# Layer norms from batch-norm statistics, with ScalarE normalising the raw rows

**Profile.** One profiled execution on the slowest core, in us unless ns is written; L12 is line 12 of the kernel. 1 busy time (PEld: TensorE's weight loads), 2 busy tenths in 40 slices (PEclk: granted clock), 3 DMA queues, 4 the chain that ended last, 5 costly groups with the idle time before them and its releaser, 6 DMA issues.

```text
span 719.5 us, 20438 instructions
## 1 busy us (share of the span) xinstructions
PE 600.1 (83%) x5361; PEld 369.3 (51%) x5361; DVE 486.5 (68%) x1712; ACT 412.2 (57%) x934; POOL 454.4 (63%) x418
## 2 busy tenths in 40 slices
PE   2898778788888888863069999999999999999991
PEld 0465555555555555552035555555555555555550
DVE  3488778777776878764127767776776767676772
ACT  1678666677756777653026655655565556555660
POOL 1111666666665767657746767676776777677676
PEclk9999999999978999975569999999999999999996
DMA  9500000010000100001223444344344444444342
GB/s 339 225 10 10 24 24 24 24 29 27 22 22 17 29 22 23 28 24 31 70 37 43 50 49 45 41 50 49 41 44 50 48 43 42 51 48 43 42 50 15
DMA packets 84338, 34.26 MB, mean 48 GB/s; under 512 B 80718, under 2 KB 81230, under 8 KB 83790
## 3 DMA queue, kind: packets, MB, share of 16 engines
q0 software_dynamic: 27792, 10.16, 15.1%
q1 hardware_dynamic: 56510, 23.68, 12.9%
HBM read 20.21 MB, written 13.41 MB: 47 GB/s over the span
## 4 chain that ended last, share of the span: by engine, by line
PE 46%; issue 5%; SPq 2%; DMA 1%; POOLq 0%; POOL 0%; another core or an unknown queue 0%; ACT 0%; DVE 0%; DVEq 0%; ACTq 0%
PE bank L549 24%; PE bank L563 14%; PE bank L531 3%; PE bank L554 2%; PE bank L573 1%; PE bank L550 1%; SPq L341 1%; DMA out<-y_out,token 1%; SPq L342 1%; POOLq L97 0%; POOL out L1165 0%; DMA xin<-expert_rows 0%; PE bank L493 0%; PE bank L555 0%
## 5 line engine op out<-in xcount | busy, mean ns | idle before, releaser
L1165 POOL DMA_INDIRECT out<-y_out,token x161 | 250.0, 1553 | 105.7 <-DVE y_out L1028 65.5
L1101 POOL DMA_INDIRECT expert_rows<-rows,slot_u x144 | 147.0, 1021 | 70.6 <-issue 38.2
L549 PE MATMUL bank<-xs,w_sb 64*128 64x384 f32 x510 | 180.8, 499 | 2.4 <-issue 1.7
L550 PE MATMUL bank<-xs,w_sb 64*128 64x384 f32 x510 | 181.0, 500 | 0.0
L1062 DVE TENSOR_TENSOR hid<-gate_h,bank 128x384 f32<-128x384 f32 x255 | 141.2, 554 | 32.6 <-ACT gate_h L706 18.1
L706 ACT ACTIVATE gate_h<-bank 128x384 f32<-128x384 f32 x255 | 125.3, 492 | 55.7 <-PE bank L550 45.8
L549 PEld LDWEIGHTS bank<-xs,w_sb 64*128 64x128 f32 x510 | 92.6, 189 | 85.0 <-issue 35.7
L563 PE MATMUL bank<-hid,w_sb 128*64 128x384 f32 x612 | 110.0, 495 | 0.0
L550 PEld LDWEIGHTS bank<-xs,w_sb 64*128 64x128 f32 x510 | 92.6, 189 | 0.0
L715 ACT ACTIVATE y_odd<-bank 64x384 f32<-64x384 f32 x51 | 24.8, 487 | 84.9 <-PE bank L563 84.9
L415 PE MATMUL bank<-v_bd,pt 128*64 128x18 f32 x1152 | 48.5, 215 | 28.9 <-ACT pt L620 27.9
(11 more groups left out here) (128 smaller groups left out, 988.1 us busy)
## 6 DMA issues: line engine op xcount, KB each, us to landing
xin<-expert_rows SPq DMA_DIRECT2D x51, 99.0 KB
xin<-expert_rows SPq DMA_DIRECT2D x51, 96.0 KB
w_sb<-w SPq DMA_DIRECT2D x1, 3072.0 KB, 23.2
out<-y_out,token POOLq DMA_INDIRECT x161
out<-res_all SPq DMA_DIRECT2D x18, 128.0 KB
expert_rows<-rows,slot_u POOLq DMA_INDIRECT x144
x_all<-x_win SPq DMA_DIRECT2D x1, 1664.0 KB, 9.8
res_all<-x_res SPq DMA_DIRECT2D x1, 1664.0 KB, 13.3
```

Of the source, the lines that this page charges most:

```text
L549: pe.matmul(ps_h[c % RING], w13_sb[0:C, e, c, :], xs[0:C, :], start=True, stop=True)
L550: pe.matmul(ps_g[c % RING], w13_sb[C:2 * C, e, c, :], xs[C:2 * C, :], start=True, stop=True).then_inc(s_h, 1)
L1101: pool.indirect_dma_start(rows_dram, bass.IndirectOffsetOnAxis(ap=slot_u[:, spar, i // 2, i % 2:i % 2 + 1], axis=0), rows[:, spar, i // 2, ...
L1165: pool.indirect_dma_start(out, bass.IndirectOffsetOnAxis(ap=token[:, c:c + 1], axis=0), y_out[:, c, :], None, compute_op=ALU.add).then_inc ...
```

**Old kernel.**

| what | value |
| --- | --- |
| median of the runs | 716.76 us |
| profiled execution, its own time / its span | 721.37 us / 719.5 us |
| TensorE (PE) busy over the span | 600.1 us (83%) |
| VectorE (DVE) busy | 486.5 us (68%) |
| ScalarE (ACT) busy | 412.2 us (57%) |
| GpSimd (POOL) busy | 454.4 us (63%) |
| 150 to 290 us, eight bodies: PE / DVE / ACT / POOL busy | 119.91 / 106.54 / 95.56 / 92.75 us of 140 |
| same stretch, mean granted TensorE clock | 0.91 |

**Task.**

```python
def _ln(v, eps):                       # eps 1e-6 for the first norm, 1e-5 for the second
    m = jnp.mean(v, axis=-1, keepdims=True)
    s = jnp.var(v, axis=-1, keepdims=True)
    return (v - m) / jnp.sqrt(s + eps)

# x: (4, 48, 48, 64) float32, 9216 tokens of 64 channels
x = x + attention(_ln(x, 1e-6))        # 8 heads of 8 in dilated 8x8 windows, rope, mask, projection
t = x.reshape(4, 2304, 64)
t = t + moe(_ln(t, 1e-5))              # 8 experts, top 2, hidden size 682, SiLU gate
```

**Patch.** Both norms take their statistics from `bn_stats` and `bn_aggr`, one instruction of each for each tile of 64 channels (eight per norm and group), instead of reductions over the whole group. There is no centred copy any more: VectorE computes `-mean * rstd` (`shift`), and ScalarE applies `Identity(x * rstd + shift)` to the raw rows in `x_all` and `res_all`, tile by tile as before. GpSimd's `center` is gone. GpSimd's root of the first norm stays behind the second pair of scatters. In the order of VectorE's body the second norm's shift stands in the next body, behind `att`. The second norm's functions, left out below, are those of the first with `res_all` and `EPS_T`; the old ones were a sum, a mean, a centring (on VectorE), squares, their sum and a variance.

```diff
-        ln1_sum = sb("ln1_sum", [P, G])
-        ln1_mean = sb("ln1_mean", [P, G])
-        ln1_c = sb("ln1_c", [P, G, C])
-        ln1_sq = sb("ln1_sq", [P, G, C])
-        ln1_var = sb("ln1_var", [P, G])
+        ln1_parts = sb("ln1_parts", [P, G, 6])
+        ln1_stats = sb("ln1_stats", [P, G, 2])
+        ln1_shift = sb("ln1_shift", [P, G])
...
+        def tile_of(tg, g):
+
+            if isinstance(tg, int):
+                return bass.ds(tg + g, 1)
+            return bass.ds(nc.s_assert_within(tg + g, g, TILES - G + g, skip_runtime_bounds_check_because="the loops step through whole groups"), 1)
...
             def normalize1(tg):
 
+                after(act, s1shift, tg, -(G - 1))
                 after(act, s1rstd, tg, -(G - 1))
-                after(act, s1c, tg, -(G - 1))
                 after(act, s_xt, tg, 1)
+                hold(act)
                 for g in range(G):
-                    mm = act.activation(xn[:, g, :, :], ln1_c[:, g, :].unsqueeze(1).to_broadcast([P, 2, C]), ACT.Copy, scale=ln1_rstd[:, g:g + 1])
+                    mm = act.activation(xn[:, g, :, :], x_all[:, tile_of(tg, g), :].to_broadcast([P, 2, C]), ACT.Identity,
+                                        bias=ln1_shift[:, g:g + 1], scale=ln1_rstd[:, g:g + 1])
                 mm.then_inc(s1xn, G)
 
             def normalize2(tg):
 
+                after(act, s2shift, tg, -(G - 1))
                 after(act, s2rstd, tg, -(G - 1))
-                after(act, s2c, tg, -(G - 1))
                 after(act, s_x2t, tg, 1)
                 after(act, s_rows, tg, 1)
+                hold(act)
                 for g in range(G):
-                    mm = act.activation(xn2[:, g, :], ln2_c[:, g, :], ACT.Copy, scale=ln2_rstd[:, g:g + 1])
+                    mm = act.activation(xn2[:, g, :], res_all[:, tile_of(tg, g), :].rearrange("p a c -> p (a c)"), ACT.Identity,
+                                        bias=ln2_shift[:, g:g + 1], scale=ln2_rstd[:, g:g + 1])
                 mm.then_inc(s2xn, G)
...
-            def ln1_total(tg):
-                after(dve, s1mean, tg, 1)
-                dve.reduce_sum(ln1_sum[:], x_all[:, tiles_of(tg), :], AX).then_inc(s1sum, G)
-
-            def ln1_average(tg):
-                after(dve, s1sum, tg, -(G - 1))
-                after(dve, s1c, tg, 1)
-                dve.tensor_scalar(ln1_mean[:], ln1_sum[:], 1.0 / C, None, ALU.mult).then_inc(s1mean, G)
-
-            def ln1_center_squares(tg):
-                after(dve, s1c, tg, -(G - 1))
-                after(dve, s1var, tg, 1)
-                dve.tensor_tensor(ln1_sq[:], ln1_c[:], ln1_c[:], ALU.mult).then_inc(s1sq, G)
-
-            def ln1_squares(tg):
-                after(dve, s1sq, tg, -(G - 1))
-                dve.reduce_sum(ln1_var[:], ln1_sq[:], AX).then_inc(s1var, G)
+            def ln1_parts_of(tg):
+                after(dve, s1stats, tg, 1)
+                hold(dve)
+                for g in range(G):
+                    mm = dve.bn_stats(ln1_parts[:, g, :], x_all[:, tile_of(tg, g), :].rearrange("p a c -> p (a c)"))
+                mm.then_inc(s1parts, G)
+
+            def ln1_statistics(tg):
+                after(dve, s1parts, tg, -(G - 1))
+                after(dve, s1shift, tg, 1)
+                hold(dve)
+                for g in range(G):
+                    mm = dve.bn_aggr(ln1_stats[:, g, :], ln1_parts[:, g, :])
+                mm.then_inc(s1stats, G)
 
             def ln1_variance(tg):
-                after(dve, s1var, tg, -(G - 1))
+                after(dve, s1stats, tg, -(G - 1))
                 after(dve, s1rstd, tg, 1)
-                dve.tensor_scalar(ln1_vare[:], ln1_var[:], 1.0 / C, EPS_C, ALU.mult, ALU.add).then_inc(s1vare, G)
-
...
             dve.wait_ge(x_in, 16)
-            ln1_total(0)
-            ln1_average(0)
+            ln1_parts_of(0)
+            ln1_statistics(0)
+            ln1_variance(0)
             dve.wait_ge(c_in, 16)
             dve.wait_ge(w_in, 16)
             for w in range(2):
                 for g in range(G):
                     mm = dve.tensor_copy(v_bd[:, g, w, :, 16:18], v_mask.unsqueeze(1).to_broadcast([P, 4, 2]))
             mm.then_inc(init_s, 1)
-            ln1_center_squares(0)
-            ln1_squares(0)
-            ln1_variance(0)
+            ln1_shifts(0)
             dve.wait_ge(init_s, 2)
...
                 if ok(new):
-                    ln1_total(new)
+                    ln1_parts_of(new)
                 if ok(out_g):
                     after(dve, s_pv, out_g, -(G - 1))
                     o = ps_pv.rearrange("p (x d) -> p x d", d=18)
                     dve.reciprocal(rden[:].rearrange("p g (a h) -> p (g a) h", h=2), o[:, :, 16:18]).then_inc(s_rden, G)
                 if ok(new):
-                    ln1_average(new)
+                    ln1_statistics(new)
                 if ok(out_g):
                     after(dve, s_rden, out_g, -(G - 1))
                     after(dve, s_ot, out_g, 1)
@@ -910,9 +915,13 @@
                                       o[:, :, 0:16].rearrange("p x (h d) -> p x h d", d=HD),
                                       rden[:].rearrange("p g (a h) -> p (g a) h", h=2).unsqueeze(3).to_broadcast([P, 4 * G, 2, HD]),
                                       ALU.mult).then_inc(s_att, G)
+                if ok(route):
+                    ln2_shifts(route)
 
                 if ok(att_g):
                     soften(att_g + 1, 1)
+                if ok(new):
+                    ln1_variance(new)
                 if ok(send):
                     place_rows(send)
                     gate_sums(send)
@@ -920,45 +929,35 @@
                     gate_divisor(send)
                     slots(send)
                     gate_reciprocal(send)
-                if ok(new):
-                    ln1_center_squares(new)
                 if ok(send):
                     gate_values(send)
                 if ok(att_g):
                     soften(att_g + 2, 2)
                 if ok(b):
                     rotate(b, ps_k, k_st, 1, rope_k, s_kst, s_sum, b - G)
-                if ok(new):
-                    ln1_squares(new)
                 if ok(out_g):
                     after(dve, s_proj, out_g, -(G - 1))
                     dve.tensor_tensor(res_all[:, tiles_of(out_g), :], ps_proj.rearrange("p (g c) -> p g c", c=C), res_all[:, tiles_of(out_g), :], ALU.add).then_inc(s_t, G)
-                if ok(new):
-                    ln1_variance(new)
-                if ok(out_g):
-                    ln2_total(out_g)
                 if ok(b):
                     rotate(b, ps_q, q_st, 0, rope_q, s_qst, s_score, b - G)
                 if ok(out_g):
-                    ln2_average(out_g)
+                    ln2_parts_of(out_g)
                 if ok(route):
                     pick(route)
                 if ok(att_g):
                     soften(att_g + 3, 3)
                 if ok(out_g):
-                    ln2_center(out_g)
+                    ln2_statistics(out_g)
                 if ok(route):
                     pick_numbers(route)
                 if ok(out_g):
-                    ln2_center_squares(out_g)
+                    ln2_variance(out_g)
                 if ok(route):
                     as_float(route)
-                if ok(out_g):
-                    ln2_squares(out_g)
+                if ok(new):
+                    ln1_shifts(new)
                 if ok(route):
                     mark_chosen(route)
-                if ok(out_g):
-                    ln2_variance(out_g)
...
-            def center(tg):
-                after(pool, s1mean, tg, -(G - 1))
-                after(pool, s1xn, tg, 1)
-                pool.tensor_tensor(ln1_c[:], x_all[:, tiles_of(tg), :], ln1_mean[:].unsqueeze(2).to_broadcast([P, G, C]), ALU.subtract).then_inc(s1c, G)
...
-            center(0)
             root(ln1_rstd, ln1_vare, s1vare, s1rstd, s1xn, 0)
...
                     softened(att_g, 0)
                     scatter(1 - par, (6, 7))
-                if ok(new):
-                    center(new)
                 if ok(send):
                     fill_meta(send, par)
...
```

More of the change, by code:

```diff
@@ L148, in build @@
         att_t = sb("att_t", [C + 1, GT])
[L149 to L153, removed]
+        ln2_parts = sb("ln2_parts", [P, G, 6])
+        ln2_stats = sb("ln2_stats", [P, G, 2])
+        ln2_shift = sb("ln2_shift", [P, G])
         ln2_vare = sb("ln2_vare", [P, G])
@@ L235, in build @@
         s_bias, s_biased = sem("v_bias_projected"), sem("proj_bias_done")
-        s1sum, s1mean, s1c, s1sq, s1var, s1vare, s1rstd, s1xn = [sem("ln1_" + n) for n in ("sum", "mean", "c", "sq", "var", "vare", "rstd", "xn")]
+        s1parts, s1stats, s1vare, s1rstd, s1shift, s1xn = [sem("ln1_" + n) for n in ("parts", "stats", "vare", "rstd", "shift", "xn")]
         s_xt, s_xtc = sem("xt_ps"), sem("xt_sb")
@@ L246, in build @@
         s_tout = sem("t_stored")
```

(37 more changed lines are left out.)

**Outcome.** Change in run time: +3.5%.

The changed kernel takes 746.89 us (median of ten runs, 739.59 to 753.85), the kernel before on the same chip 718.44 us (716.66 to 723.86). The ratio is 1.0354, 95% interval 1.0313 to 1.0395: slower by 3.5%, outside the predicted range of 710.0 to 719.5 us. The ratio leaves out three of the ten runs (750.91 to 753.85 us), which are over 1.5% above the fastest; so the medians differ by more than the ratio says. The profiled execution took 747.99 us with a span of 746.1 us.

A forecast was written before the change was run, and what follows sets the result against it. No engine is full in a body of about 17.5 us; TensorE and ScalarE hand work to and fro. 716.8 - 2.0 (start) + 1.0 (ScalarE) - 0.5 (VectorE's slack) gave 715.3 us, range 710.0 to 719.5.

The forecast's parts named there:

- VectorE has slack, and what it saves becomes longer waiting: Attention stage: VectorE idles 1.8 us a body before rotating k; saves about 1 us a body, mostly becoming longer waiting.
- The sum: Whole kernel: 716.8 - 2.0 + 1.0 - 0.5 for some use of VectorE's slack, 715.3 us.
- ScalarE's normalisations are on the path; 0.05 to 0.1 us a body for addresses and bias: Attention bodies: per-tile addresses and a bias lengthen ScalarE's normalisations, about 1 us over 17 bodies.
- the 0.3 us at which the prediction saw 720 us: Attention bodies: addresses and bias costing ScalarE 0.3 us in each of 17, 5 us less the start's 2, gives 720 us.
- the way to a slower end that the prediction named: Attention bodies: per-tile addresses and bias cost ScalarE 0.3 us in each of 17, 720 us; slower by over 0.3% had chance 0.20.
- The start gains about 2 us: Kernel start: the root runs ahead of the wait for constants, saving root, two passes and variance, about 2 us less the shift.
- The drain keeps its time: Drain: paced by GpSimd's scatters, so its time stays unchanged.

**Why the prediction was wrong.**

The main cause of the 3.5% is TensorE's clock; about 2.1 of the 3.5 points go with it. The statistics by `bn_stats` and `bn_aggr` change when VectorE does its work, not how much TensorE has to do; TensorE's idle time then brings its clock from 2.4 to 1.2 GHz more often. In the profiled runs it was low for 76 us of the stretch from 45 to 315 us after the change against 22 us before, and a body with a long fall took 20 to 22 us instead of about 17. Three comparisons show it. With the statistics alone put into the kernel before, ScalarE's and GpSimd's work untouched, it took 752.7 us, 4.7% more than before. With ten dummy matmuls a body in TensorE's waits, the changed kernel came from 3.5% down to 1.1% above the kernel before (725.3 us), and the kernel with the statistics alone from 4.7% to 0.7% (725.6 us). The same matmuls took only 0.4% off the kernel before (714.7 us). The changed kernel's own runs go the same way: the mean granted clock over the span was 0.918 in the run of 739.59 us, 0.909 at 742.16 us and 0.895 at 747.80 us.

- **"VectorE has slack, and what it saves becomes longer waiting."** It saved about what was said, 14.9 us of busy time over the span, or 0.8 us for each of 18 groups: four `bn_stats` take 0.60 us and four `bn_aggr` 0.37 us, against estimates of 0.55 and 0.35. The wait ahead of the rotation of k grew from 1.8 to 2.5 us a body, and that ahead of the softmax from 0.45 to 2.3 us. The failed step is the conclusion that this costs nothing. The sum held every body at its old length but for ScalarE's 0.05 to 0.1 us, and had no term for the granted clock; measured, a body went from 17.1 to 19.2 us on average. The clock stood at 0.91 for 150 to 290 us in the table of the profile before, so it already fell in this stage, and what more falls would cost had to be asked.
- **"ScalarE's normalisations are on the path; 0.05 to 0.1 us a body for addresses and bias."** Mis-sized: a bias that is read from SBUF adds 92 ns to each of the second norm's instructions (337 to 429 ns) and 75 ns to the first norm's (420 to 495 ns). Four of the second norm take 1.42 us instead of 1.05, four of the first 1.65 instead of 1.29. That is 0.73 us a body, over twice the 0.3 us at which the prediction saw 720 us. The Trainium skill, ScalarE: Activation LUTs, What ACT_TABLE_LOAD costs, gives about 93 ns for each per-partition pointer operand. The trace agrees for the second norm and shows less for the first. But it is not shown to make the kernel slow: with the bias left out the durations fell back and the kernel still took 749.6 us, 6.6 us of it for one more expert block. With the clock held up by dummy matmuls, all of the change and the statistics alone are 1.1% and 0.7% above the kernel before, which their intervals do not tell apart. So the way to a slower end that the prediction named had its condition met, and was not the main cause.
- **"The start gains about 2 us."** The table load starts 1.3 us earlier and the first transposes 1.0 us earlier (11.45 against 12.41 us). The first four `bn_stats` and `bn_aggr` take 1.1 us where the sum and the mean took 0.7, the shift stands behind the root, and the first four normalisations take 0.37 us longer. Right in kind, half in size.
- **"The drain keeps its time."** Right: from the first softmax of the last group to the experts' first matmul it is 61.3 us before (304.4 to 365.7 us) and after (332.0 to 393.3 us). The loss was made ahead of it.

Left open: why these statistics bring more falls. VectorE's relief was the theory. Padding VectorE gave back 1.5 of the changed kernel's 3.5 points and 2.3 of the 4.7 points of the kernel with the statistics alone, but a relief of about 0.8 us a body without new instructions cost about 0.4%, not clear of zero and at most 1.2%, and the padded kernels stayed 2% slow. So the relief alone does not explain it. The places at which VectorE's steps end, against those of TensorE and ScalarE, may matter; no run isolates one. Open as well is why 1.0 to 1.5% (7 to 10 us) stays with the clock up; the last section shows where in a body it is lost.

**What to carry to other kernels.**

Where TensorE is some 85% busy and its granted clock is already below 1.00 in places, price a change by the clock too: look for the stretch of a body in which TensorE idles most, and compare body lengths with and without a fall (here 17 against 20 to 22 us). A change in when an engine with slack does its work is then not free of risk. A test with dummy matmuls in TensorE's waits tells how much of a loss is the clock, if the kernel before gets them too; here they made that one 0.4% faster. A per-partition bias on short ScalarE instructions costs 0.08 to 0.09 us each, so it belongs in the sum even where it turns out to be hidden.

**What the runs showed that was not expected.**

Padding made kernels faster: with three useless VectorE passes a body the changed kernel came from 3.5% to 2.1% above the kernel before.

The same score matmuls let the softmax start at very different distances with the clock at 1.00 in both. In the kernel before with dummy matmuls in TensorE's waits (timeline):

```profile
231.03 1.09 PE L393 MATMUL bank<-k_bd,q_st 64*64 64x256 f32 x16
...
232.20 0.69 DVE L867 TENSOR_REDUCE smax<-bank 128x8 f32<-128x512 f32 x1
```

In the kernel with the statistics alone and the same dummy matmuls:

```profile
237.65 1.09 PE L395 MATMUL bank<-k_bd,q_st 64*64 64x256 f32 x16
...
240.22 0.69 DVE L863 TENSOR_REDUCE smax<-bank 128x8 f32<-128x512 f32 x1 [1.55 <-PE bank L395]
```

VectorE comes 1.17 us after the start of the scores and finds them done in the first; in the second it waits until 2.57 us after it. The next three bodies take 16.5 to 16.8 us in the first and 17.7 to 17.9 us in the second. The difference lies in one part of the body, from the rotation of k to the next body's first softmax. In the kernel before with dummy matmuls:

```profile
241.80 0.75 DVE L877 SCALAR_TENSOR_TENSOR k_st<-bank,wqkv_sb,consts 128x512 f32<-128x512 f32 x1 [1.33 <-PE bank L497]
...
249.00 0.69 DVE L867 TENSOR_REDUCE smax<-bank 128x8 f32<-128x512 f32 x1 [0.29 <-PE bank L393]
```

In the kernel with the statistics alone and dummy matmuls:

```profile
249.63 0.75 DVE L873 SCALAR_TENSOR_TENSOR k_st<-bank,wqkv_sb,consts 128x512 f32<-128x512 f32 x1 [1.71 <-PE bank L499]
...
258.02 0.69 DVE L863 TENSOR_REDUCE smax<-bank 128x8 f32<-128x512 f32 x1 [1.58 <-PE bank L395]
```

This part takes 7.2 us in the first and 8.4 us in the second; the rest, from the softmax to the next rotation of k, takes 9.6 us (232.20 to 241.80) and 9.4 us (240.22 to 249.63). In the second kernel VectorE waits 1.5 to 1.6 us at this place in every body from 113 to 310 us, 16.7 us in eleven bodies; in the first 5.7 us in twelve. TensorE's ends are modelled in the trace, so it does not say what holds the scores back; the waits are of the size of what stays open with the clock up.
